# Split queries and keys kept on chip with masked key copies; shifted position scores added on VectorE

## The chip, the cores and the metric

The kernel runs on all 8 cores of one Trainium2 chip. Each core computes 4 of the 32 sequences (batches) on its own; no data passes between cores. The metric is the device time in microseconds of the slowest core.

## The reference

`x` is 32 x 128 x 256 f32, `ctx` has the same shape. Four gated residual steps follow each other:

```
x = x + tanh(g0) * cross(layernorm(x), ctx)          # 16 heads of 16, queries from x, keys and values from ctx, biases
x = x + tanh(g1) * ragged(layernorm(x))              # own layernorm with weight and bias, 8 heads of 32;
                                                     # the four slices of 32 tokens use 256, 128, 64, 32 input features
x = x + tanh(g2) * (layernorm(x) * decayed running sum of ctx*ctx)   # factor 0.9 per token
x = x + tanh(g3) * block(layernorm(x))               # block: relative attention, then mixture of experts
```

The relative attention (16 heads of 16) adds a position score to each query-key score:

```
ac = einsum("bihd,bjhd->bhij", q, k)
bd = einsum("bihd,phd->bhip", q, p)[i, i - j + S - 1]      # shifted by the row
att = softmax((ac + bd) * scale)
```

The experts: 32 of hidden size 128, a router that takes the 4 best of 32 by a sigmoid, `sum_e gate_e * (relu(x2 @ keys_e) @ values_e)`.

## The kernel before

Everything of a core's 4 batches stays in SBUF. `SEQUENCE` lists 12 steps: cross for batches 0 to 3, ragged for 0 to 3, relative for 0 to 3. The engines follow an order that a planner (`timetable()`) makes when the kernel is built: each stage (`qk`, `high`, `low`, `store`, `load`, `scores`, `max`, `exp`, `transpose`, `copy_pT`, `values` and so on) has a cost in ns, inputs, and an urgency from the longest way to the end, shifted by a hand-set `HASTE` per step. Each engine then issues its stages in that order, in order, with semaphore waits. SP holds nearly all DMAs in one such queue.

**Scores.** TensorE multiplies in f16, so queries and keys are split in a high part (ScalarE, `high_parts`, L893 to L901) and a low part (VectorE, `low_parts`, L1080 and L1085), both in `qk_parts`. A product needs three terms: high-high, high-low, low-high. With heads of only 16 or 32 rows, the kernel stacks the terms along the 128 rows: `store_parts` (L537 to L542) writes the parts to `qk_scratch` in HBM in three DMAs, twice over, and `load_stack` (L550) reads them back as `qk_stack`, in which a head has its terms below each other. Then `scores` (L748) is one small matmul per head: 128 query columns by 128 key columns, four heads to a bank (a unit). A cross or relative step has 4 units, a ragged one 2. All 12 steps go this way. `qk_parts` and `qk_scratch` have two slots each, `qk_stack` three.

**Softmax of a unit.** `maxima` (L1093) takes four negated maxima from the bank in one VectorE reduction; `exps` (L920) has four ScalarE activations with an accumulated sum each; `transposes` (L758), `copy_pT` (L1099 on VectorE or L927 on ScalarE) and `values` (L769) follow. A score bank is free for the next unit when the exponentials are done.

**Position scores.** For each relative unit TensorE multiplies stacked queries by the stacked position table (`rel_products`, L734), ScalarE copies the rows (L912), `store_rel` (L555) writes them to `rel_scratch` in HBM, `load_shifted` (L565) reads them back with a row stride one short, into `rel_shifted` (`bd` in the code). `scores` first multiplies `bd` by the identity in f32 into the bank (L746, two records a unit), then adds the four head products to it.

**Experts.** 16 chunks of 2 experts. SP stages the f32 weights in four buffers (L530, L531), GpSimd scales them (L627), ScalarE takes the high part (L952), GpSimd the low part (L634), all from about 35 us on between the attention's work. The 32 expert pairs `q` run for group 0 (batches 0 and 1, 16 pairs) and group 1 (batches 2 and 3). A pair is `hidden` (L831, 12 matmuls of 256 columns), `hidden_high` on ScalarE (L972), `hidden_low` on VectorE (L1157), `outputs` (L852, two times 6 matmuls) and four additions on VectorE (L1170). Group 0 starts when the relative step of batch 1 is done, and then mixes with the relative steps of batches 2 and 3. Other lines named below: projections L684, normalization L1016, `stats` L1006 and L1008, constants L998.

Of the kernel before, what the change touches and what calls it, by code (L numbers as in the profile page):

```python
# [36 lines left out]
STACKS = 3  # L37
CHUNK = 2
# [116 lines left out]
def timetable():  # L155
# [33 lines left out]
    for n in range(STEPS):  # L189
# [19 lines left out]
        add("act", "high", n, 0, 530 if rel else 1000, [("qk", n, 0), ("store", n - 2, 0)])  # L209
        add("dve", "low", n, 0, 670 if rel else 1050, [("high", n, 0)], frees=3)  # L210
        add("sp", "store", n, 0, 1950, [("low", n, 0), ("load", n - 2, 0)], moves=1460, last=360)
        add("sp", "load", n, 0, 500, [("store", n, 0), ("scores", n - STACKS, units(n - STACKS) - 1)], moves=1460)
# [8 lines left out]
        for u in range(units(n)):  # L221
            k = unit_index(n, u)
            if rel:
# [7 lines left out]
                add("sp", "rel_load", n, u, 450, [("rel_store", n, u), ("scores", *four)], moves=730)  # L231
# [25 lines left out]
    for c in range(CHUNKS):  # L257
        free = [("split_low", c - STAGES, 1)] + ([("decayed_copy", B - 1, 0)] if c == STAGES - 1 else [])
        add("sp", "stage", c, 0, 1400, free, moves=1100, last=360)
        for i in range(2):  # L260
            add("pool", "scale", c, i, 1120, [("stage", c, 0)])
            add("act", "split_high", c, i, 530, [("scale", c, i)])
            add("pool", "split_low", c, i, 1120, [("split_high", c, i)])
# [91 lines left out]

def norm_index(i, n):

    return sum(kind(j) >= min(i, RELATIVE) for j in range(n + 1))
# [25 lines left out]
def build(nc, a, out):  # L384
    with ExitStack() as ctx:
# [40 lines left out]
        parts, stack = sb("qk_parts", [P, 2, 2, 2, KT * S], F16), sb("qk_stack", [P, STACKS, 2, GROUPS, KT, S], F16)  # L426
# [12 lines left out]
        vst = [sb(f"vals_staged{i}", [P, CHUNK, D]) for i in range(STAGES - 1)] + [ctxn[:, 2:4]]  # L439
        x2p = [sb(f"x2T_{part}", [P, KT, B * S], F16) for part in ("hi", "lo")]  # L440
        hT = [[sb(f"hT{i}_{part}", [P, B * S], F16) for part in ("hi", "lo")] for i in range(2)]
# [36 lines left out]
        qk_done, qk_hi, qk_split, parts_stored, stack_loaded = sem("qk_done"), sem("qk_hi"), sem("qk_split"), sems("parts_stored", 2), sems("stack_loaded", STACKS)  # L478
        v_done, v_copied = sem("v_done"), sem("v_copied")
# [18 lines left out]
        with nc.Block() as block:  # L498
            @block.sync
            def _(sp):  # L500
# [32 lines left out]
                def store_parts(n):  # L533

                    if n >= 2:
                        sp.wait_ge(stack_loaded[(n - 2) % STACKS], 16 * ((n - 2) // STACKS + 1))
                    sp.wait_ge(qk_split, n + 1)  # L537
                    q, k = qk_scratch[n % 2][0], qk_scratch[n % 2][1]
                    sp.dma_start(k.rearrange("p (i j) w -> p i (j w)", i=2),
                                 parts[:, n % 2, 1].rearrange("p j w -> p (j w)").unsqueeze(1).to_broadcast([P, 2, 2 * KT * S])).then_inc(parts_stored[n % 2], 16)  # L540
                    for j in range(2):
                        sp.dma_start(q[:, j:TERMS:2], parts[:, n % 2, 0]).then_inc(parts_stored[n % 2], 16)  # L542

                def load_stack(n):

                    if n >= STACKS:
                        sp.wait_ge(scores_done, unit_index(n - STACKS + 1, 0))
                    sp.wait_ge(parts_stored[n % 2], 48 * (n // 2 + 1))
                    src = bass.AP(qk_scratch[n % 2], 0, [[D, P], [32 * TERMS * D, 2 * GROUPS], [1, D]])
                    sp.dma_start(stack[:, n % STACKS].rearrange("p q u k s -> p (q u) (k s)"), src).then_inc(stack_loaded[n % STACKS], 16)  # L550
# [6 lines left out]
                def load_shifted(n, u):  # L557
# [4 lines left out]
                    if b:  # L562
                        sp.wait_ge(scores_done, unit_index(step(RELATIVE, b - 1), u) + 1)
# [95 lines left out]
            def _(pe):  # L659
# [61 lines left out]
                def half(n, p):  # L721

                    return slice(0, P) if kind(n) == RAGGED else slice(p * (P // 2), (p + 1) * (P // 2))

                def rel_products(n, h):
# [4 lines left out]
                    if h == 0:  # L730
                        pe.wait_ge(stack_loaded[n % STACKS], 16 * (n // STACKS + 1))
                    wait(pe, rel_copied, j)
                    for i, (r, t, p, head) in enumerate(members(n, h // 2)[2 * (h % 2):2 * (h % 2) + 2]):
                        ins = nc.tensor.matmul(bF[:, i * RELP:(i + 1) * RELP], stack[half(n, p), n % STACKS, 0, r, t, :], pos[half(n, p), r, t, :], start=True, stop=True)  # L734
                    ins.then_inc(rel_done, 1)

                def scores(n, u):
                    k = unit_index(n, u)
                    pe.wait_ge(stack_loaded[n % STACKS], 16 * (n // STACKS + 1))

                    wait(pe, probs_ready, last_in_bank(score_bank, k) + 1)
                    rel = kind(n) == RELATIVE
                    if rel:

                        pe.wait_ge(rel_loaded[u], 16 * (batch(n) + 1))
                        nc.tensor.matmul(banks[score_bank(k)][:], m["ident"], bd[:, u].rearrange("p h s -> p (h s)"), start=True, stop=False)  # L746
                    for i, (r, t, p, h) in enumerate(members(n, u)):
                        ins = nc.tensor.matmul(banks[score_bank(k)][:, i * S:(i + 1) * S], stack[half(n, p), n % STACKS, 0, r, t, :], stack[half(n, p), n % STACKS, 1, r, t, :],  # L748
                                               start=not rel, stop=not rel or i == 3)
# [488 lines left out]
```

## Time and profile before

| | |
|---|---|
| median of 3 runs | 302.76 us (298.95 to 303.38) |
| span of the profiled execution, slowest core | 300.6 us (cores: 289.5 to 300.6) |
| median of cores 0 to 3, granted clock | 292.1 us, 0.940 |
| median of cores 4 to 7, granted clock | 293.9 us, 0.926 |
| TensorE matmul, busy share | 81% |
| VectorE | 68% |
| ScalarE | 50% |
| GpSimd | 36% |
| DMA | 41.58 MB, 138 GB/s in the mean |

The page gives the profiled execution's span, from the first to the last instruction, and no device time of its own beside it; the timed runs lie around it. Busy times are from the slowest core. Matmuls are pipelined, so the mean duration of one is longer than the distance to the next. The granted clock is the share of its full speed that TensorE was given. An idle time is put down to what ended it.

### The profile page before, as it was taken

The numbers are of one execution on the slowest core, as the hardware profiler recorded it, in microseconds if no ns is written. First come the engines' busy times: TensorE is split into PE (matmuls) and PEld (weight loads), VectorE is DVE, ScalarE is ACT, GpSimd is POOL, SyncE is SP. The second block draws the span as 40 slices with busy tenths as digits, with TensorE's granted clock in tenths as the row PEclk, the third lists the DMA queues.
The fourth block names the chain that finished last, engine by engine and source line by source line (L and its number), as shares of the span: only waits on it lengthen the run. The fifth ranks groups of instructions, "written<-read, shape, count | busy, mean of one in ns | idle before, by whom it ended". The sixth has DMA issues, their size and how long they took to land.

```text
span 300.6 us, 5867 instructions; the slowest of 8 cores (289.5 to 300.6 us)
## 1 busy us (share of the span) xinstructions
PE 242.0 (81%) x1880; PEld 176.9 (59%) x1880; DVE 205.3 (68%) x548; ACT 150.9 (50%) x543; POOL 107.2 (36%) x155
## 2 busy tenths in 40 slices
PE   0456794997764668749978997999999999999994
PEld 0445562766553547316434546577766779788883
DVE  1343685897879784943732484767677899988886
ACT  2033993888965556535954675543464333221220
POOL 3143127786795776783755142000000020000000
PEclk9979999899999897966975895999999999999999
DMA  5888899522889655899995366242331000100001
GB/s 96 228 244 257 245 222 271 161 72 77 198 274 262 168 145 159 237 258 226 261 273 128 105 175 176 75 137 70 105 108 37 2 0 3 35 2 0 2 3 35
DMA packets 57629, 41.58 MB, mean 138 GB/s; under 512 B 2944, under 2 KB 56448, under 8 KB 57472
## 3 DMA queue, kind: packets, MB, share of 16 engines
q1 hardware_dynamic: 57168, 41.13, 49.9%
q8 instruction: 16, 0.26, 0.4%
q14 instruction: 13, 0.11, 0.2%
q10 hardware_dynamic: 432, 0.08, 0.1%
HBM read 25.47 MB, written 15.73 MB: 137 GB/s over the span
## 4 chain that ended last, share of the span: by engine, by line
PE 51%; DMA 21%; DVE 14%; issue 5%; SPq 3%; ACT 3%; POOL 1%; DVEq 0%; ACTq 0%
PE bank L831 13%; PE bank L852 11%; PE bank L684 7%; DMA rel_shifted<-rel_scratch 5%; PE bank L746 5%; DMA qk_stack<-qk_scratch 5%; PE bank L758 4%; DMA rel_scratch<-rel_rows 4%; DMA ctxT<-in_ctxT 3%; DMA relative_weights<-in_relative_weights 3%; PE bank L748 3%; DVE t L1170 2%; PE bank L769 2%; PE bank L784 2%; PE bank L711 1%
## 5 line engine op out<-in xcount | busy, mean ns | idle before, releaser
L920 ACT ACTIVATE probs<-bank,neg_max 128x128 f32<-128x128 f32 x160 | 56.3, 368 | 23.7 <-DVE neg_max L1093 20.6
L1170 DVE SCALAR_TENSOR_TENSOR t<-bank,gate,t 128x256 f32<-128x256 f32 x124 | 53.1, 476 | 10.3 <-PE bank L852 8.0
L1093 DVE TENSOR_REDUCE neg_max<-bank 128x4 f32<-128x512 f32 x40 | 27.2, 685 | 27.2 <-PE bank L748 23.4
L972 ACT ACTIVATE hT_hi<-bank 128x512 f16<-128x512 f32 x32 | 19.1, 598 | 51.4 <-PE bank L852 36.3
L604 POOL TENSOR_TENSOR var<-mean_var,eps 128x1 f32<-128x1 f32 x28 | 6.9, 247 | 89.0 <-DVE mean_var L1008 88.6
L852 PE MATMUL bank<-vals_hi,hT_hi 128*128 128x256 f16 x128 | 35.0, 273 | 1.2 <-DVE t L1170 0.7
L852 PE MATMUL bank<-vals_hi,hT_lo 128*128 128x256 f16 x128 | 34.9, 273 | 0.0
L852 PE MATMUL bank<-vals_lo,hT_hi 128*128 128x256 f16 x128 | 34.9, 273 | 0.0
L920 ACT ACTIVATION_READ_ACCUMULATOR probs<-bank,neg_max 128x1 f32 x160 | 33.1, 207 | 0.0
L912 ACT ACTIVATE rel_rows<-bank 128x512 f32<-128x512 f32 x32 | 19.1, 598 | 18.9 <-DMA rel_scratch<-rel_rows 11.4
L758 PE MATMUL bank<-shape_constants,probs 128*128 128x128 f32 x160 | 26.1, 292 | 0.5 <-ACT probs L920 0.3
L748 PEld LDWEIGHTS bank<-qk_stack 64*128 64x128 f16 (+1 forms) x160 | 9.6, 99 | 28.2 <-issue 19.5
L1157 DVE SCALAR_TENSOR_TENSOR hT_lo<-bank,hT_hi 128x512 f16<-128x512 f32 x32 | 21.8, 683 | 5.2 <-ACT hT_hi L972 5.2
L831 PE MATMUL bank<-x2T_hi,keys_hi 128*128 128x256 f16 x128 | 25.0, 277 | 0.4 <-DVE hT_lo L1157 0.4
L831 PE MATMUL bank<-x2T_lo,keys_hi 128*128 128x256 f16 x128 | 24.9, 277 | 0.0
L831 PE MATMUL bank<-x2T_hi,keys_lo 128*128 128x256 f16 x128 | 24.8, 276 | 0.0
L748 PE MATMUL bank<-qk_stack 64*128 64x128 f16 (+1 forms) x160 | 16.1, 229 | 8.8 <-DMA qk_stack<-qk_scratch 7.3
L746 PE MATMUL bank<-rel_shifted,shape_constants 128*128 128x512 f32 x32 | 20.2, 717 | 1.5 <-DMA rel_shifted<-rel_scratch 1.5
L758 PEld LDWEIGHTS bank<-shape_constants,probs 128*128 128x128 f32 x160 | 18.3, 146 | 4.4 <-issue 2.0
L734 PE MATMUL bank<-pos_stack,qk_stack 64*128 64x256 f16 x64 | 13.3, 290 | 8.5 <-ACT rel_rows L912 7.6
L769 PE MATMUL bank<-probsT,v 128*32 128x128 f32 x320 | 16.3, 286 | 4.6 <-DVE probsT L1099 4.4
L1099 DVE COPY probsT<-bank 128x512 f32<-128x512 f32 x28 | 19.0, 682 | 1.2 <-PE bank L769 0.8
(132 smaller groups left out, 503.1 us busy)
## 6 DMA issues: line engine op xcount, KB each, us to landing
rel_scratch<-rel_rows SPq DMA_DIRECT2D x16, 512.0 KB, 4.5
qk_stack<-qk_scratch SPq DMA_DIRECT2D x12, 512.0 KB, 6.7
rel_shifted<-rel_scratch SPq DMA_DIRECT2D x16, 256.0 KB, 4.3
qk_scratch<-qk_parts SPq DMA_DIRECT2D x12, 256.0 KB, 2.8
qk_scratch<-qk_parts SPq DMA_DIRECT2D x24, 128.0 KB, 2.9
keys_staged<-in_keys SPq DMA_DIRECT2D x24, 128.0 KB, 4.7
vals_staged<-in_values SPq DMA_DIRECT2D x12, 256.0 KB, 5.4
cross_weights<-in_cross_weights SPq DMA_DIRECT2D x2, 512.0 KB, 10.2
```

Source lines behind the costliest of these rows:

```text
L684: ins = nc.tensor.matmul(ps[:, t, :], w[:, k, t * P:(t + 1) * P], src[:, k, :], start=(k == 0), stop=(k == KT - 1))
L746: nc.tensor.matmul(banks[score_bank(k)][:], m["ident"], bd[:, u].rearrange("p h s -> p (h s)"), start=True, stop=False)
L748: ins = nc.tensor.matmul(banks[score_bank(k)][:, i * S:(i + 1) * S], stack[half(n, p), n % STACKS, 0, r, t, :], stack[half(n, p), n % STAC ...
L758: ins = nc.tensor.transpose(banks[pT_bank(k)][:, i * S:(i + 1) * S], pr[:, k % 2, i, :], m["ident"])
L769: ins = nc.tensor.matmul(psY[32 * r:32 * r + 32, t, :], v[:, b, p, t * P + 32 * r:t * P + 32 * r + 32], prT[:, k % 2, i, :], start=(p == 0 ...
L831: ins = nc.tensor.matmul(banks[hidden_bank(q)][:, j * width:(j + 1) * width], keys[kp][:, k, CHUNK * c + j, :], x2p[xp][:, k, group * widt ...
L852: ins = nc.tensor.matmul(banks[bank][:, t * D:(t + 1) * D], hT[q % 2][hp][:, j * width + t * P:j * width + (t + 1) * P], vals[vp][:, e, :] ...
L912: nc.scalar.activation(relrow[:, u % 2, 2 * i:2 * i + 2, :], bF[:].rearrange("p (h r) -> p h r", h=2), ACT.Copy).then_inc(rel_copied, 1)
L920: ins = nc.scalar.activation(pr[:, k % 2, i, :], banks[score_bank(k)][:, i * S:(i + 1) * S], ACT.Exp, bias=nmax[:, k % 2, i:i + 1], accum_ ...
L1093: nc.vector.tensor_reduce(nmax[:, k % 2], banks[score_bank(k)][:].rearrange("p (h s) -> p h s", h=4), AX, ALU.max, negate=True).then_inc(m ...
L1157: nc.vector.scalar_tensor_tensor(hT[q % 2][1][:], banks[hidden_bank(q)][:], 0.0, hT[q % 2][0][:], ALU.max, ALU.subtract).then_inc(h_ready, 1)
L1170: nc.vector.scalar_tensor_tensor(acc[:, b], part, own, acc[:, b], ALU.mult, ALU.add).then_inc(y_added, 1)
```

## The change

- Cross and ragged steps no longer store and reload. `mask` is a new VectorE stage: it copies a step's keys (high and low part, 512 f16 per row) once for each head of a block, multiplied by a column that is one on that head's rows and zero elsewhere. A cross step has two such stages of 4 copies, a ragged one has one of 4. The masks are made from the identity by two reductions at the start.
- Their `scores` are three matmuls of 512 columns over all 128 rows: high queries by masked high keys, high by low, low by high.
- The copies lie in memory that is used later: cross keys in `bd` and in two slots of `qk_stack`, ragged keys in the place of the last 8 experts' keys. So the first relative load waits for the last cross scores, and the high parts of the last 4 chunks wait for the last ragged scores. `hT` moves into `ctxT`; `qk_parts` has three slots.
- Relative steps keep store and reload. The identity product is gone. `maxima` waits for the reload, then per head adds bank and `bd`, writes the negated sum over `bd` and takes its minimum, which is the negated maximum. The exponentials read `bd` with scale -1. The bank is free after the maxima, the reload of the next batch waits for the exponentials.
- The planner has the new stages, costs and inputs; `HASTE` is unchanged.

```diff
+SLOTS = 3
+BLOCKS = 8
+FAR = 3.0e38
...
-        add("act", "high", n, 0, 530 if rel else 1000, [("qk", n, 0), ("store", n - 2, 0)])
+        user = n - SLOTS
+        add("act", "high", n, 0, 530 if rel else 1000, [("qk", n, 0)] + ([("store", user, 0) if kind(user) == RELATIVE else ("scores", user, units(user) - 1)] if user >= 0 else []))
...
+        for part in range((2, 1, 0)[layer]):
+            add("dve", "mask", n, part, 800, [("low", n, 0)] + ([("scores", n - 2, units(n) - 1)] if b >= 2 else []))
+        if rel:
...
-            add("pe", "scores", n, u, 1080 if rel else 240, [("load", n, 0), ("rel_load", n, u)] + ([("exp", *unit(user))] if user >= 0 else []))
-            add("dve", "max", n, u, 600, [("scores", n, u)])
+            operands = ("load", n, 0) if rel else ("mask", n, u % 2 if layer == CROSS else 0)
+            add("pe", "scores", n, u, 240 if rel else 700, [operands] + ([("max" if kind(unit(user)[0]) == RELATIVE else "exp", *unit(user))] if user >= 0 else []))
+            add("dve", "max", n, u, 1150 if rel else 600, [("scores", n, u), ("rel_load", n, u)] + ([("exp", *unit(k - 2))] if k >= 2 else []))
...
                     if b:
-                        sp.wait_ge(scores_done, unit_index(step(RELATIVE, b - 1), u) + 1)
+                        sp.wait_ge(probs_ready, unit_index(step(RELATIVE, b - 1), u) + 1)
...
+                def terms(n, u):
+
+                    slot, (t, p) = batch(n) % 2, (u // 2, u % 2) if kind(n) == CROSS else (u, 0)
+                    cols = slice(t * S, (t + 1) * S)
+                    for i, j in ((0, 0), (0, 1), (1, 0)):
+                        if kind(n) == CROSS:
+                            own = cross_keys[slot][:, p::2, j, cols]
+                        else:
+                            own = ragged_keys[slot].rearrange("p k (g e) s -> p k g (e s)", g=2)[:, :, :, (2 * j + t) * S:(2 * j + t + 1) * S]
+                        yield parts[:, n % SLOTS, 0, i, cols], own
...
+                    if user >= unit_index(step(RELATIVE, 0), 0):
+                        pe.wait_ge(max_ready, user + 1)
+                    else:
+                        wait(pe, probs_ready, user + 1)
+                    if kind(n) == RELATIVE:
+                        pe.wait_ge(stack_loaded[b % STACKS], 16 * (b // STACKS + 1))
+                        for i, (r, t, p, h) in enumerate(members(n, u)):
+                            ins = nc.tensor.matmul(bank[:, i * S:(i + 1) * S], stack[half(p), b % STACKS, 0, r, t, :], stack[half(p), b % STACKS, 1, r, t, :], start=True, stop=True)
+                    else:
+                        pe.wait_ge(keys_masked, masked_count(n, u))
+                        for i, (q, own) in enumerate(terms(n, u)):
+                            ins = nc.tensor.matmul(bank[:], q, own, start=(i == 0), stop=(i == 2))
...
+                        if kind(n) == RELATIVE:
+                            ins = nc.scalar.activation(pr[:, k % 2, i, :], bd[:, u, i], ACT.Exp, scale=-1.0, bias=nmax[:, k % 2, i:i + 1], accum_out=sums[:, b, h:h + 1])
...
+                def mask_keys(n, part):
+
+                    b = batch(n)
+                    if b == part == 0:
+                        dve.wait_ge(masks_set, 2)
+                    dve.wait_ge(qk_split, n + 1)
+                    if b >= 2:
+                        dve.wait_ge(scores_done, unit_index(n - 1, 0))
+                    own = parts[:, n % SLOTS, 1].rearrange("p i w -> p (i w)")
+                    for r in range(GROUPS):
+                        if kind(n) == CROSS:
+                            dst, mask = cross_keys[b % 2][:, 2 * r + part].rearrange("p i w -> p (i w)"), cross_masks[:, 2 * r + part:2 * r + part + 1]
+                        else:
+                            dst, mask = ragged_keys[b % 2][:, r // 2, 4 * (r % 2):4 * (r % 2) + 4].rearrange("p e s -> p (e s)"), ragged_masks[:, r:r + 1]
+                        ins = nc.vector.tensor_scalar(dst, own, mask, None, ALU.mult)
+                    ins.then_inc(keys_masked, 1)
...
+                    if kind(n) == RELATIVE:
+
+                        dve.wait_ge(rel_loaded[u], 16 * (batch(n) + 1))
+                        for i in range(4):
+                            ins = nc.vector.tensor_tensor_reduce(bd[:, u, i], banks[score_bank(k)][:, i * S:(i + 1) * S], bd[:, u, i], -1.0, FAR, ALU.add, ALU.min, nmax[:, k % 2, i:i + 1])
+                        ins.then_inc(max_ready, 1)
+                        return
```

## Rows read from the trace of the kernel before

**Rows 1.** The page: its header and the busy time of each engine.
```profile
span 300.6 us, 5867 instructions; the slowest of 8 cores (289.5 to 300.6 us)
...
PE 242.0 (81%) x1880; PEld 176.9 (59%) x1880; DVE 205.3 (68%) x548; ACT 150.9 (50%) x543; POOL 107.2 (36%) x155
```

**Rows 2.** Stretches: bounds, length, busy PE, PEld, DVE, ACT, POOL, clock, DMA share, GB/s.
```profile
28.60:50.00 21.40, 17.86 (x172) 12.47 (x172) 13.79 (x34) 17.50 (x84) 6.45 (x9) 1.00 0.94 256
50.00:130.00 80.00, 55.71 (x450) 41.86 (x450) 65.81 (x180) 52.48 (x210) 60.81 (x86) 0.94 0.66 180
130.00:170.00 40.00, 33.98 (x164) 18.19 (x164) 14.10 (x37) 23.67 (x81) 22.52 (x27) 0.70 0.81 218
170.00:186.20 16.20, 13.46 (x95) 8.68 (x93) 11.36 (x32) 11.51 (x40) 5.43 (x6) 0.86 0.55 158
186.20:243.00 56.80, 56.41 (x475) 40.01 (x476) 41.44 (x98) 24.75 (x83) 0.89 (x2) 0.98 0.26 75
...
258.80:293.70 34.90, 34.90 (x320) 31.29 (x321) 30.44 (x68) 7.76 (x13) 0.00 (x0) 1.00 0.03 9
```

**Rows 3.** Chain of waits, two pieces of the experts: start, length, engine and line.
```profile
258.78 1.47 PE bank L852 x12
260.25 1.31 PE bank L831 x12
```

**Rows 4.** Chain of waits from the first low parts to the first scores.
```profile
16.45 0.87 DVE qk_parts L1085 x3
...
21.63 6.91 DMA qk_stack<-qk_scratch
...
28.59 0.41 PE bank L748 x8
```

**Rows 5.** Timeline: low parts and first scores of ragged batch 0.
```profile
62.61 1.11 DVE L1085 SCALAR_TENSOR_TENSOR qk_parts<-bank,cols,qk_parts 128x128 f16<-128x128 f32 x4
...
72.16 0.40 PE L748 MATMUL bank<-qk_stack 128*128 128x128 f16 x4
```

**Rows 6.** Timeline: scalar forms in SBUF, and a split on GpSimd.
```profile
18.95 0.35 DVE L998 TENSOR_SCALAR rows<-rows,tanh_gates 128x256 f32<-128x256 f32 x1 [1.00 <-DMA shape_constants<-in_fixed]
19.22 0.35 DVE L999 TENSOR_SCALAR shape_constants<-shape_constants,tanh_gates 128x256 f32<-128x256 f32 x1
...
84.80 0.40 DVE L1016 TENSOR_SCALAR xn<-t,mean_var,rstd 128x256 f32<-128x256 f32 x1
...
98.15 1.23 DVE L1016 TENSOR_SCALAR xn<-aux_all,mean_var,rstd 128x256 f32<-128x256 f32 x1
...
98.08 1.15 POOL L634 TENSOR_TENSOR vals_lo<-vals_staged,vals_hi 128x512 f16<-128x512 f32 x1
```

**Rows 7.** Chain of waits through the relative attention of batches 0 and 1.
```profile
124.95 8.97 DMA rel_shifted<-rel_scratch
...
134.06 2.04 PE bank L746 x2
...
168.81 1.05 PE bank L746 x2
```

**Rows 8.** Groups by line and shape: count, busy us, mean ns of one.
```profile
L920 ACT ACTIVATION_READ_ACCUMULATOR probs<-bank,neg_max 128x1 f32 x160 | 33.1, 207 | 0.0
L1093 DVE TENSOR_REDUCE neg_max<-bank 128x4 f32<-128x512 f32 x40 | 27.2, 685 | 27.2 <-PE bank L748 23.4 <-issue 3.6
...
L746 PE MATMUL bank<-rel_shifted,shape_constants 128*128 128x512 f32 x32 | 20.2, 717 | 1.5 <-DMA rel_shifted<-rel_scratch 1.5
...
L1085 DVE SCALAR_TENSOR_TENSOR qk_parts<-bank,cols,qk_parts 128x128 f16<-128x128 f32 x32 | 9.0, 342 | 7.0 <-ACT qk_parts L901 6.9
```

**Rows 9.** Identity products (L746) alone, in the mixed stretch: PE and PEld busy.
```profile
186.20:243.00 56.80, 7.65 (x14) 2.09 (x14) 0.98 0.26 75
```

**Rows 10.** Reload of shifted scores: idle time of TensorE before L746, and landing.
```profile
  DMA rel_shifted<-rel_scratch: 1.5, 2
...
DMA to landing us min/median/max: 2.7/4.3/9.0
```

More of the change, by code:

```diff
@@ L208, in timetable @@
         add("pe", "qk", n, 0, 1800, [("input_copy", n, 0), ("scale_queries", 0, 0), ("scale_wq", layer, 0)], takes=3)
-        add("act", "high", n, 0, 530 if rel else 1000, [("qk", n, 0), ("store", n - 2, 0)])
+        user = n - SLOTS
+        add("act", "high", n, 0, 530 if rel else 1000, [("qk", n, 0)] + ([("store", user, 0) if kind(user) == RELATIVE else ("scores", user, units(user) - 1)] if user >= 0 else []))
         add("dve", "low", n, 0, 670 if rel else 1050, [("high", n, 0)], frees=3)
-        add("sp", "store", n, 0, 1950, [("low", n, 0), ("load", n - 2, 0)], moves=1460, last=360)
-        add("sp", "load", n, 0, 500, [("store", n, 0), ("scores", n - STACKS, units(n - STACKS) - 1)], moves=1460)
+        for part in range((2, 1, 0)[layer]):
+            add("dve", "mask", n, part, 800, [("low", n, 0)] + ([("scores", n - 2, units(n) - 1)] if b >= 2 else []))
+        if rel:
+            early = [("load", n - 2, 0)] if b >= 2 else []
+            add("sp", "store", n, 0, 1950, [("low", n, 0)] + early, moves=1460, last=360)
+            add("sp", "load", n, 0, 500, [("store", n, 0), ("scores", n - STACKS, units(n - STACKS) - 1) if b >= STACKS else ("scores", step(CROSS, B - 1), 3)], moves=1460)
         add("pe", "v", n, 0, 950, [("input_copy", n, 0)] + ([fetched("relative_vo")] if rel else []), takes=3)
@@ L261, in timetable @@
             add("pool", "scale", c, i, 1120, [("stage", c, 0)])
-            add("act", "split_high", c, i, 530, [("scale", c, i)])
+            add("act", "split_high", c, i, 530, [("scale", c, i)] + ([("scores", step(RAGGED, B - 1), 1)] if (c + 1) * CHUNK > E - 2 * GROUPS else []))
             add("pool", "split_low", c, i, 1120, [("split_high", c, i)])
@@ L439, in build @@
         vst = [sb(f"vals_staged{i}", [P, CHUNK, D]) for i in range(STAGES - 1)] + [ctxn[:, 2:4]]
+        cross_masks, ragged_masks = sb("cross_masks", [P, BLOCKS]), sb("ragged_masks", [P, GROUPS])
+        per_block = lambda flat, blocks: flat.rearrange("p (g i w) -> p g i w", g=blocks, i=2)
+        cross_keys = [per_block(bd[:].rearrange("p u h s -> p (u h s)").bitcast(F16), BLOCKS), per_block(stack[:, 0:2].rearrange("p n q u k s -> p (n q u k s)"), BLOCKS)]
+        ragged_keys = [keys[i][:, :, E - 2 * GROUPS:] for i in range(2)]
         x2p = [sb(f"x2T_{part}", [P, KT, B * S], F16) for part in ("hi", "lo")]
-        hT = [[sb(f"hT{i}_{part}", [P, B * S], F16) for part in ("hi", "lo")] for i in range(2)]
+        hT = [[ctxT[:, 2 * i + part].rearrange("p k s -> p (k s)").bitcast(F16) for part in range(2)] for i in range(2)]
         sel, rest, gate, top = sb("sel", [P, B, E]), sb("rest", [P, B, E]), sb("gate", [P, B, E]), sb("top", [P, B, 8])
@@ L747, in scores @@
-                    for i, (r, t, p, h) in enumerate(members(n, u)):
-                        ins = nc.tensor.matmul(banks[score_bank(k)][:, i * S:(i + 1) * S], stack[half(n, p), n % STACKS, 0, r, t, :], stack[half(n, p), n % STACKS, 1, r, t, :],
-                                               start=not rel, stop=not rel or i == 3)
+                    k, b = unit_index(n, u), batch(n)
+                    user, bank = last_in_bank(score_bank, k), banks[score_bank(k)]
+                    if user >= unit_index(step(RELATIVE, 0), 0):
+                        pe.wait_ge(max_ready, user + 1)
+                    else:
+                        wait(pe, probs_ready, user + 1)
@@ L890, in high_parts @@
                         act.wait_ge(bq_scaled, 2)
-                    wait(act, parts_stored[n % 2], 48 * (n // 2))
+                    if n >= SLOTS:
+                        if kind(n - SLOTS) == RELATIVE:
+                            b = batch(n - SLOTS)
+                            act.wait_ge(parts_stored[b % 2], 48 * (b // 2 + 1))
+                        else:
+                            act.wait_ge(scores_done, unit_index(n - SLOTS + 1, 0))
                     act.wait_ge(qk_done, n + 1)
@@ L896, in high_parts @@
                         for i, ps in enumerate((psQ, psK)):
-                            ins = nc.scalar.activation(parts[:, n % 2, i, 0].rearrange("p (k s) -> p k s", k=KT), ps, ACT.Copy)
+                            ins = nc.scalar.activation(parts[:, n % SLOTS, i, 0].rearrange("p (k s) -> p k s", k=KT), ps, ACT.Copy)
                     else:
@@ L900, in high_parts @@
                             for t in range(KT):
-                                ins = nc.scalar.activation(parts[:, n % 2, i, 0, t * S:(t + 1) * S], ps[:, t, :], ACT.Identity, bias=bias[:, t:t + 1])
+                                ins = nc.scalar.activation(parts[:, n % SLOTS, i, 0, t * S:(t + 1) * S], ps[:, t, :], ACT.Identity, bias=bias[:, t:t + 1])
                     ins.then_inc(qk_hi, 1)
@@ L1078, in low_parts @@
                         for i, ps in enumerate((psQ, psK)):
-                            hi, lo = (parts[:, n % 2, i, part].rearrange("p (k s) -> p k s", k=KT) for part in range(2))
+                            hi, lo = (parts[:, n % SLOTS, i, part].rearrange("p (k s) -> p k s", k=KT) for part in range(2))
                             ins = nc.vector.tensor_tensor(lo, ps, hi, ALU.subtract)
```

60 lines of the change are left out of this document (32 added, 28 removed).

## The prediction

> **What bounds the kernel now.** I read the per-core spans first (no die stands apart), then the page, the busy time by stretches, the chain of waits, the grouped instructions and single stretches of the timeline. All sums are made against the profiled span of 300.6 us [rows 1]; the median of the three timed runs is 302.76 us, 2.2 us more, and I add those 2.2 us at the end.
>
> TensorE is busy 81% of the span [rows 1], but not evenly. The stretches [rows 2] show four regimes.
> - 28.6 to 130 us, cross and ragged attention with the start of the relative one. From 50 to 130 VectorE is busy 65.8 of 80 us (82%), TensorE 55.7, GpSimd 60.8, ScalarE 52.5. No engine is full, but VectorE has least room.
> - 130 to 186.2 us, relative attention of batches 0 and 1. VectorE is busy only 25.5 of 56.2 us. DMA is at 0.81 of its engines in the first 40 us, and TensorE is granted 0.70 of its clock there. The chain alternates between store-and-reload of the position scores and slow TensorE work.
> - 186.2 to 243 us, expert group 0 mixed with relative attention of batches 2 and 3. TensorE is busy 56.4 of 56.8 us, VectorE 41.4.
> - 258.8 to 293.7 us, experts only, TensorE busy throughout. Two pieces of the chain, 1.47 and 1.31 us, are the two halves of one expert pair; pairs follow at about 2.6 us [rows 3]. Nothing in the change touches this rate.
>
> So the end is: start of the experts (186.2), plus 114.4 us in which TensorE is busy nearly throughout. The change can move the start of the experts and thin out the mixed stretch.
>
> **Part A: queries and keys stay on chip (cross, ragged).** Removed for each of eight steps: three stores, one reload, four issues on SP, and a trip in the chain. For the first step the low parts end at 17.3 us and the first scores start at 28.59: 11.3 us, of which 6.9 are the reload [rows 4]. For the first ragged step the low parts end at 63.7 and scores start at 72.16: 8.4 us [rows 5].
>
> Added: mask instructions on VectorE, 8 per cross step and 4 per ragged step, 48 in all, each 128x512 f16 from SBUF to SBUF. No such row exists. Nearest is a scalar multiply of 128x256 f32 in SBUF: 0.35 us long, and the next one starts 0.27 us later [rows 6]. I take 0.27 us as the lower bound (twice the elements at half the bytes each) and the reduction of 512 elements at 0.685 us [rows 8] as the upper bound without contention. But the same SBUF-to-SBUF scalar form is 0.40 us at 84.80 and 1.23 us at 98.15, where GpSimd has a 1.15 us split running [rows 6]. So a mask next to GpSimd work may take up to about 1.1 us. GpSimd is 76% busy from 50 to 130, where the ragged masks fall, and 30% before 50, where most cross masks fall. I take 0.27 for the 32 cross masks and 0.6 for the 16 ragged ones: 8.6 + 9.6 = 18 us of VectorE. Bounds: 48 x 0.27 = 13 us, and 48 x 1.1 = 53 us.
>
> The rule that speaks against this change is in the Trainium skill, SBUF — State Buffer, its rules on the shared port pair: a VectorE instruction in a two-port mode and a GpSimd instruction exclude each other for the whole of one. By that rule a run of masks beside the weight splits would cost about 1.2 us each, the trace agrees with its 0.40 against 1.23, and the sum would shift towards the third rival below.
>
> Scores themselves: four small matmuls end 0.40 us after they start [rows 5], and what follows overlaps part of it, so I count 0.25. The new form is three of 512 columns. Six matmuls of 256 columns take 0.66 us in the experts (1.31 for twelve [rows 3]), so 512 columns are 0.22 and three are 0.66. This adds 0.4 us x 24 units = 10 us on TensorE, spread over a stretch with 24 us of TensorE room from 50 to 130 alone. I cost it at nothing, covered by that room; without cover it is 10 us.
>
> What is the latency worth? Two trips of about 10 and 8 us lie on the chain of batch 0, less 1.1 us of masks each: 16 us at most. Against this stands VectorE's room. From 28.6 to 130 it works 13.8 + 65.8 = 79.6 us. With 18 us more that is 98 us, and it would start some 10 us earlier, at about 18.6. At today's 82% it would need 119 us and end at 138, later than 130. At 92%, which it nearly keeps in the densest expert stretch (30.4 of 34.9 us is 87%), 106 us, ending at 125. The order favours batches 0 and 1, which decide when experts start, and VectorE is idle for over half of 130 to 186 and can finish batches 2 and 3 there. I take -7 us, between 0 and -16.
>
> **Part B: shifted position scores on VectorE, batches 0 and 1.** Removed: the f32 product with the identity ahead of each unit. It has 32 records of 717 ns for 16 units [rows 8]; in the chain it takes six pieces between 134.06 and 169.86, the first 2.04 and the last 1.05, together 8.6 us [rows 7]. It is long here because the granted clock is 0.70 [rows 2]. Added: the reduction of 0.685 us becomes four combined add-and-minimum instructions over 128 elements. Nearest is a two-input VectorE instruction of 128x128 from PSUM: 342 ns, four in 1.11 us [rows 5, 8]. If each also carries an accumulator read as ScalarE's does (207 ns [rows 8]), it is 4 x 0.48 = 1.9. Bounds 1.1 and 1.9; I take 1.4, so +0.7 us a unit, four units of the chain: +2.8. The exponentials read SBUF instead of PSUM; I leave their price unchanged. Part B: -8.6 + 2.8 = -6 us.
>
> Also the wait for the shifted scores moves from TensorE's queue to VectorE's. Behind it on TensorE stood the projections of the next batch and the next position products; these now run early. Behind it on VectorE stand norms, copies of transposed probabilities and, later, the experts' low parts and additions. The reload lands late here: 8.97 us [rows 7]. The load also has to wait for the exponentials of the batch before, not its scores. The store ahead of the load covers that, so I cost it at nothing; uncovered it would be the maximum and the exponentials of one unit.
>
> **Part C: the mixed stretch.** Seven of the sixteen identity products fall into 186.2 to 243 and cost 7.65 us there [rows 9], in a stretch where TensorE is full. VectorE gets 7 x 0.7 = 4.9 us more on 41.4, over a stretch of about 50 us: 93% busy. That is tight, so part of the gain is lost. I take -5, between 0 and -7.65.
>
> Sum: 300.6 - 7 - 6 - 5 = 282.6 us span, plus 2.2 = 284.8. I predict 285 us.
>
> **Rivals.**
> 1. The latency is cashed in fully: A is -16, B -7, C -7. Time 302.8 - 30 = 273, range 267 to 276. For it: VectorE's room after 130. Against: 82% before it. Chance 0.2.
> 2. Masks and additions eat the gain in the first stretch: masks collide with GpSimd at 1.1 us, A becomes +3 to -1, C shrinks to -3, B -5. Time 302.8 - 5 = 298, range 292 to 301. For it: the 1.23 us row. Chance 0.25.
> 3. Slower: VectorE stands in front of a late reload in the mixed stretch. Today TensorE waited only 1.5 us for it [rows 10], but the reload takes 4.3 us in the median, up to 9.0, and the order is made for a quicker landing. Each us that a reload is late stops the experts' low part and additions, on which TensorE now runs 2.6 us a pair. The gain of 18 us is used up when the eight mixed units wait 2.3 us each; at the 4.3 us landing they cost 34 us: 302.8 - 18 + 34 = 319. For it: the queue is in order. Against: after 186 DMA is at only 0.26, and the store runs well ahead. Chance 0.1.
>
> **How the numbers follow.** The forecast (276 to 292) has chance 0.45. Two per cent is about what a measurement of this kernel can tell from no change: 296.7 and 308.8. Forecast and rival 1 are faster (0.65); of rival 2 about 0.1 is faster and 0.15 the same; of rival 3 0.01 is the same, 0.09 slower. That gives 0.75, 0.16, 0.09. The range that leaves out no more than 0.2 goes from 268 to 300: it leaves out rival 3, the lower end of rival 1 and the top of rival 2.
>
> **What would show it.** A: first scores start at 18 to 20 us, not 28.6; masks read 0.27 to 0.35 us at 20 us and up to 1.1 beside GpSimd; VectorE is above 85% from 50 to 120.  B: no identity product; the granted clock from 120 to 170 is about as low as before; the experts start at 170 to 177. C: from their start to the end it is 107 to 111 us, not 114.4. It would be wrong if VectorE idles in the mixed stretch for the reload, if a mask takes over 0.7 us in the first 50 us, or if the store and reload of position scores, not TensorE, hold back batches 0 and 1, as then part B gives nothing.

## The result and the profile after

The change made the kernel slower: 314.66 us in the median of four runs (313.25 to 317.34) against 301.76 for the kernel before beside it, ratio 1.044 with a 95% interval of 1.034 to 1.054. The prediction was 285 (268 to 300), faster. Of every kernel some executions are slower, with a lower granted clock or one late core; medians below are over all runs, ratios over the undisturbed ones alone.

The page of the changed kernel, header, busy times and DMA:

```profile
span 311.5 us, 5888 instructions; the slowest of 8 cores (303.6 to 311.5 us)
...
PE 248.2 (80%) x1824; PEld 180.1 (58%) x1824; DVE 230.8 (74%) x710; ACT 152.4 (49%) x543; POOL 108.1 (35%) x155
...
DMA  4997000275622041486887866430054000100000
...
q1 hardware_dynamic: 42320, 32.74, 37.4%
```

The transfers did go: 41.13 MB on that queue before, 32.74 now, and DMA stands idle from 30 to 55 us. VectorE works 25.5 us more than in [rows 1], TensorE 6 us more.

Busy time by stretches (bounds, length, then PE, PEld, DVE, ACT, POOL with counts, granted clock, DMA share, GB/s); experts start at 200.6 here:

```profile
28.60:50.00 21.40, 17.87 (x128) 11.86 (x129) 14.80 (x35) 14.89 (x75) 6.45 (x6) 0.84 0.04 11
50.00:130.00 80.00, 59.67 (x410) 41.29 (x409) 69.27 (x180) 50.44 (x204) 56.42 (x79) 0.87 0.36 85
130.00:170.00 40.00, 30.30 (x155) 18.39 (x154) 19.02 (x85) 19.82 (x60) 22.83 (x31) 0.66 0.78 220
170.00:200.60 30.60, 22.09 (x144) 12.91 (x143) 19.37 (x90) 21.27 (x74) 7.55 (x9) 0.70 0.64 190
200.60:257.40 56.80, 55.43 (x482) 42.03 (x481) 44.30 (x144) 25.43 (x83) 0.89 (x2) 0.92 0.21 62
...
269.60:304.50 34.90, 34.87 (x320) 31.27 (x321) 30.50 (x68) 7.76 (x13) 0.00 (x0) 1.00 0.03 9
```

Against [rows 2]: in 34.9 us of experts alone TensorE is as busy as before, with the same 320 matmuls. From the experts' start to the end it is 111 us instead of 114.4. All of the loss lies ahead of the experts, which start 14 us later on this core. Each profile is that of the slowest core; in the median of the eight cores the experts start at 198.2 us instead of 177.9, 20 us later. VectorE is at 87% from 50 to 130 (82% before), and the granted clock there is 0.87 instead of 0.94.

Where the delay begins is in the timeline. In the changed kernel, the first scores and maxima, the value projection of cross batch 0, and its end:

```profile
17.32 1.92 PE L786 MATMUL bank<-rel_shifted,qk_parts 128*128 128x512 f16 x6
...
21.30 2.84 DVE L1152 TENSOR_SCALAR qk_stack<-qk_parts,cross_masks 128x512 f16<-128x512 f16 x4
24.07 0.68 DVE L1167 TENSOR_REDUCE neg_max<-bank 128x4 f32<-128x512 f32 x1
...
33.73 1.03 PE L735 MATMUL bank<-cross_weights,ctxT 128*128 128x256 f32 x4
...
52.17 0.48 DVE L1194 SCALAR_TENSOR_TENSOR x_all<-bank,tanh_gates,x_all 128x256 f32<-128x256 f32 x1
...
100.59 0.42 DVE L1197 TENSOR_TENSOR x_all<-x_all,y 128x256 f32<-128x256 f32 x1
```

The same points in the kernel before: value projection and end of cross batch 0, end of ragged batch 0.

```profile
28.93 1.13 PE L711 MATMUL bank<-cross_weights,ctxT 128*128 128x256 f32 x4
...
43.05 0.47 DVE L1120 SCALAR_TENSOR_TENSOR x_all<-bank,tanh_gates,x_all 128x256 f32<-128x256 f32 x1
...
89.10 1.30 DVE L1123 TENSOR_TENSOR x_all<-x_all,y 128x256 f32<-128x256 f32 x1
```

The first scores start at 17.3, 11.3 us earlier than in [rows 4], as planned. But cross batch 0 ends at 52.6, 9 us later. Its first maximum waits in VectorE's queue behind constants, whose transfer lands at 19.1, and behind low parts and masks of batch 1, until 24.07. Its value projection stands behind scores of batch 1 on TensorE until 33.73. The lead of 11 us is gone before the first step ends, and the lag of 9 us has grown to 10.6 us at the end of ragged batch 0. In the median of the eight cores it is 9 us at the first point, 13 at the second and 20 at the experts' start. So the delay begins in the first step, and more than half of it comes behind.

### The profile page after: what moved, and what is told of

Its sections match the earlier page's. It is cut to its first block, busy times and chain, and to the rows that moved or that the text cites. A ratio compares the mean times of both kernels' runs of the same rounds, so it can differ in the third digit from the quotient of the medians.

```text
span 311.5 us, 5888 instructions; the slowest of 8 cores (303.6 to 311.5 us)
## 1 busy us (share of the span) xinstructions
PE 248.2 (80%) x1824; PEld 180.1 (58%) x1824; DVE 230.8 (74%) x710; ACT 152.4 (49%) x543; POOL 108.1 (35%) x155
## 3 DMA queue, kind: packets, MB, share of 16 engines
q1 hardware_dynamic: 42320, 32.74, 37.4%
## 4 chain that ended last, share of the span: by engine, by line
PE 43%; DVE 24%; DMA 11%; issue 9%; ACT 8%; SPq 2%; POOL 1%; DVEq 0%; ACTq 0%
PE bank L868 13%; PE bank L889 11%; PE bank L708 5%; DMA shape_constants<-in_fixed 4%; DVE qk_stack L1152 3%; DVE neg_max L1167 3%; PE bank L795 3%; PE bank L821 2%; DVE t L1244 2%; ACT probs L965 2%; PE bank L769 2%; DMA rel_scratch<-rel_rows 2%; DMA qk_stack<-qk_scratch 2%; ACT probs L963 2%; DMA rel_shifted<-rel_scratch 2%
## 5 line engine op out<-in xcount | busy, mean ns | idle before, releaser
L889 PE MATMUL bank<-vals_hi,ctxT 128*128 128x256 f16 x256 | 49.7, 277 | 1.0 <-DVE t L1244 0.5
L1019 ACT ACTIVATE ctxT<-bank 128x512 f16<-128x512 f32 x32 | 19.1, 597 | 57.8 <-PE bank L889 36.4
L965 ACT ACTIVATE probs<-bank,neg_max 128x128 f32<-128x128 f32 x96 | 33.9, 368 | 23.4 <-DVE neg_max L1167 20.3
L889 PE MATMUL bank<-vals_lo,ctxT 128*128 128x256 f16 x128 | 35.4, 276 | 0.0
L1231 DVE SCALAR_TENSOR_TENSOR ctxT<-bank,ctxT 128x512 f16<-128x512 f32 x32 | 21.9, 684 | 10.2 <-ACT ctxT L1019 10.1
L889 PEld LDWEIGHTS bank<-vals_hi,ctxT 128*128 128x128 f16 x256 | 25.5, 100 | 6.5 <-issue 2.4
L963 ACT ACTIVATE probs<-rel_shifted,neg_max 128x128 f32<-128x128 f32 x64 | 24.8, 392 | 1.3 <-DVE neg_max L1164 0.7
L1164 DVE CUSTOM_DVE_ANT_0 rel_shifted<-bank,rel_shifted 128x128 f32<-128x128 f32 x64 | 14.7, 286 | 12.8 <-DMA rel_shifted<-rel_scratch 12.3
L965 ACT ACTIVATION_READ_ACCUMULATOR probs<-bank,neg_max 128x1 f32 x96 | 19.8, 206 | 0.0
L806 PE MATMUL bank<-probsT,v 128*32 128x128 f32 x320 | 17.3, 310 | 1.2 <-DVE yT L1185 0.6
L658 POOL TENSOR_TENSOR vals_lo<-vals_staged,vals_hi 128x512 f16<-128x512 f32 x12 | 14.1, 1174 | 10.9 <-ACT vals_hi L999 10.9
```

The source lines that it names most:

```text
L889: ins = nc.tensor.matmul(banks[bank][:, t * D:(t + 1) * D], hT[q % 2][hp][:, j * width + t * P:j * width + (t + 1) * P], vals[vp][:, e, :] ...
L963: ins = nc.scalar.activation(pr[:, k % 2, i, :], bd[:, u, i], ACT.Exp, scale=-1.0, bias=nmax[:, k % 2, i:i + 1], accum_out=sums[:, b, h:h ...
L965: ins = nc.scalar.activation(pr[:, k % 2, i, :], banks[score_bank(k)][:, i * S:(i + 1) * S], ACT.Exp, bias=nmax[:, k % 2, i:i + 1], accum_ ...
L1019: nc.scalar.activation(hT[q % 2][0], banks[hidden_bank(q)][:], ACT.Relu).then_inc(h_hi, 1)
L1231: nc.vector.scalar_tensor_tensor(hT[q % 2][1], banks[hidden_bank(q)][:], 0.0, hT[q % 2][0], ALU.max, ALU.subtract).then_inc(h_ready, 1)
```

## Experiments

Three theories. Price: the masks fill VectorE. Order: the planner, fed with the new costs but the old haste values, issues the stages in a worse order, above all in the first steps. Third: the relative half costs. In every run the kernel before ran beside it; the ratio is against that. Its own median moved between 298.9 and 301.8 us from one session to the next, so a difference of 2 us between runs of two sessions says little.

**One half each.** The relative half alone: the kernel before with

```diff
-            add("dve", "max", n, u, 600, [("scores", n, u)])
+            add("dve", "max", n, u, 1150 if rel else 600, [("scores", n, u), ("rel_load", n, u)] + ([("exp", *unit(k - 2))] if k >= 2 else []))
...
-                        nc.tensor.matmul(banks[score_bank(k)][:], m["ident"], bd[:, u].rearrange("p h s -> p (h s)"), start=True, stop=False)
```

and `maxima`, `exps` and the bank's wait as in the change.

> The kernel before with the relative half of the change alone: identity product gone, shifted scores added on VectorE, exponentials from SBUF. Cross and ragged steps store and reload as before. Theory 1 (price: the masks fill VectorE) and theory 2 (order: the new plan delays batch 0 and leaves queues waiting) both put the loss on the other half, so this is 292 to 298 us against 301.8. Theory 3 (the relative half itself costs) says 303 or more.

Measured: 294.88 us in the median of five runs against 298.86: one of 287.23, and four from 294.70 to 297.06. No interval is given. The profiled run is the one of 287.23, so its rows flatter this half. Its chain of waits at the start of the experts, its stretches and its wait for the reload:

```profile
175.84 2.56 PE bank L831 x12
```

```profile
130.00:175.60 45.60, 37.75 (x226) 22.64 (x227) 26.09 (x131) 33.30 (x109) 24.44 (x28) 0.69 0.82 232
175.60:230.00 54.40, 53.07 (x485) 40.66 (x485) 43.45 (x150) 27.75 (x93) 3.16 (x4) 0.96 0.28 81
```

```profile
DVE rel_shifted L1100 <- DMA rel_shifted<-rel_scratch: 9.4, 7, 3.1
```

Experts start 10.6 us earlier than in [rows 2] and take 110 us to the end instead of 114.4. The slowest core of the kernel before starts its experts late, though: in the median of the eight cores it is 173.6 us instead of 177.9, 4.3 us earlier, and 109.8 us to the end instead of 114.2. So this half gains in both places that parts B and C named, and the third theory falls. The on-chip half alone is the changed kernel with the same edit taken back:

> The changed kernel with the relative half taken back: masked keys on chip, but identity product on TensorE and one reduction per unit. Theories 1 and 2: the loss of 13 us and the gain that the relative half would have had, 316 to 322 us. Theory 3: about 302.

Measured: 316.49 against 298.86, ratio 1.052 (1.036 to 1.069). The loss is the on-chip half's.

**The order of before, all instructions of after.** `timetable()` is that of the kernel before, and then

```diff
+    order["sp"] = [key for key in order["sp"] if not stored(key)]
...
+    for n in range(2 * B):
+        for part in range((2, 1)[kind(n)]):
+            behind = [("low", n, 0)] + ([("max", n - 2, units(n) - 1)] if batch(n) >= 2 else []) + ([("mask", n, 0)] if part else [])
+            dve.insert(max(dve.index(key) for key in behind) + 1, ("mask", n, part))
```

> The changed kernel's instructions, all of them, but every engine issues them in the order of the kernel before (its plan, costs and inputs), the cross and ragged stores and reloads struck out of SP's queue and each mask set right behind its low parts, or behind the maxima that free its slot. Theory 2: the loss goes, 288 to 300 us. Theory 1: VectorE's work is the same, 308 to 316 us.

Measured: 301.68 against 298.86, ratio 1.010 (1.002 to 1.018). The same instructions in the old order take 13 us less than in the new one. It does not reach the 288 to 300 that was expected. The same for the on-chip half alone:

> The on-chip half alone (identity product and reduction as before) in the order of the kernel before. The relative half was worth some 4 us or more alone. If it is worth the same here, this is 305 to 309 us against 301.7 for both halves in that order, and the on-chip half costs 6 us or more against the kernel before even in its order. If the relative half is worth nothing here, 301 to 303.

Measured: 306.04 against 300.0, ratio 1.025 (1.004 to 1.047). So the relative half is worth some 4 us here too, and the on-chip half costs about 6 us even in the old order, with an interval from 1 to 14.

**The price of the masks.** Each mask instruction covers 64 of its 512 columns; the rest of the copies is filled with zeros once, by GpSimd at the start, so seven eighths of the masked keys are left out and the scores are not the reference's. A first form of this edit, without the filling, gave no time.

```diff
-                        ins = nc.vector.tensor_scalar(dst, own, mask, None, ALU.mult)
+                        ins = nc.vector.tensor_scalar(dst[:, 0:64], own[:, 0:64], mask, None, ALU.mult)
```

> The changed kernel in its own order, each mask instruction cut to 64 of its 512 columns; seven eighths of the masked keys are left at zero, filled once by GpSimd at the start (some 5 us of GpSimd while it is idle), so scores are not the reference's. Price theory (masks fill VectorE, 26.6 us of it in the profile): 300 us or less against 315. Order theory: what VectorE sheds is idle behind other waits, 308 to 314.

Measured: 310.26 against 300.0, ratio 1.043 (1.028 to 1.058). The median is 4.4 us less than with full masks, the ratio nearly the same as the 1.044 there. But an eighth of the columns is not an eighth of the time. Mask groups with full masks (busy us, mean ns of one), and then with short ones:

```profile
L1152 DVE TENSOR_SCALAR qk_stack<-qk_parts,cross_masks 128x512 f16<-128x512 f16 x16 | 9.8, 673 | 0.0
...
L1152 DVE TENSOR_SCALAR rel_shifted<-qk_parts,cross_masks 128x512 f16<-128x512 f16 x16 | 6.4, 466 | 0.1
```

```profile
L1158 DVE TENSOR_SCALAR rel_shifted<-qk_parts,cross_masks 128x64 f16<-128x64 f16 x16 | 6.3, 498 | 0.2
...
L1158 DVE TENSOR_SCALAR qk_stack<-qk_parts,cross_masks 128x64 f16<-128x64 f16 x16 | 5.2, 391 | 0.0
```

All 48 together fall only from 26.6 to 19.4 us of VectorE, not by seven eighths. In the old order:

> As the short masks, but in the order of the kernel before, where the full masks gave 301.7 us. If the masks' price on VectorE is what keeps the on-chip half from gaining in a good order, this is 288 to 295 us. If the wider score products or the lost clock are, it stays at 299 to 302.

Measured: 299.75 against 300.0, ratio 1.003 (0.996 to 1.011), 2 us less than with full masks, not 7 to 14. The masks fall from 20.9 to 14.2 us here. Then, besides, only one of the three score products is kept:

```diff
-                        for i, (q, own) in enumerate(terms(n, u)):
-                            ins = nc.tensor.matmul(bank[:], q, own, start=(i == 0), stop=(i == 2))
+                        for i, (q, own) in enumerate(list(terms(n, u))[:1]):
+                            ins = nc.tensor.matmul(bank[:], q, own, start=True, stop=True)
```

> As the short masks in the order of the kernel before (299.75 us), and each cross or ragged unit keeps one of its three score products of 512 columns, so the low terms are left out too and the scores are not the reference's. It takes some 0.43 us x 24 = 10 us off TensorE before 130 us. If wider products are what is left of the on-chip half's cost, 293 to 296 us; if it is the order's fit, 298 to 301.

Measured: 299.21 against 298.88, ratio 1.004 (0.998 to 1.010). The wider products cost nothing that shows in this order, as predicted. Taking 7 us of masks off VectorE gave at most 4.4 us in the new order and 2 in the old one; what the 14 to 19 us that stayed cost is not shown by these runs. What speaks against price as the main cause is the order: 13 us of the loss go with all masks at full length.

**Other haste values, no other edit.** The values were chosen so that the plan gets shorter. For the changed kernel:

```diff
-HASTE = [-5000, 0, 0, -2000, -5000, 0, 5000, 2000, 5000, 0, 0, 0]
+HASTE = [1000, 0, 0, -2000, -5000, 0, 2000, 0, -2000, 2000, 20000, 0]
```

> The changed kernel with other hand-set haste values per step (cross batch 0 from -5000 to 1000, relative batch 2 from 0 to 20000 and four others), chosen so that the plan's own length falls from 252.2 to 238.7 us, below the 243.3 of the kernel before. Order theory: 290 to 302 us against 315. Price theory: 308 us or more, as VectorE's work is unchanged.

Measured: 294.72 against 300.0, ratio 0.989 (0.973 to 1.004): 20 us less with the same instructions. Cross batch 0 and ragged batch 0 end here:

```profile
37.03 0.47 DVE L1194 SCALAR_TENSOR_TENSOR x_all<-bank,tanh_gates,x_all 128x256 f32<-128x256 f32 x1
...
88.81 0.68 DVE L1197 TENSOR_TENSOR x_all<-x_all,y 128x256 f32<-128x256 f32 x1
```

One value alone, cross batch 0 from -5000 to -3000:

> The changed kernel with one haste value altered: cross batch 0 from -5000 to -3000. The plan's own length falls from 252.2 to 243.3 us, most of it in the cross steps (the update of cross batch 0 at 35.5 instead of 38.0). If the loss is the order of the first steps, 303 to 308 us against 314.7. If the loss sits in the later steps, 311 or more.

Measured: 300.36 against 301.1, ratio 1.001 (0.997 to 1.006). One number takes 14 us off, more than the 7 to 12 that were expected. On the slowest core the end of cross batch 0 moves only from 52.6 to 50.4 (in the median of the cores from 52.8 to 47.3), but the steps interleave otherwise from there on, and the experts' first products come earlier (first and last start):

```profile
L868 PE MATMUL bank<-x2T_hi,keys_hi x128: 269/273/421, 184.9 to 290.3; 128*128 128x256 f16 x128
```

They start at 184.9, against 200.4 in the changed kernel. The other large value alone, relative batch 2 from 0 to 20000:

> The changed kernel with the other large step of the retuned values alone: relative batch 2 from 0 to 20000 (plan 252.2 to 250.1 us). It leaves the first steps as they are and brings batch 2 through ahead of batch 3 in the mixed stretch. If the order of the first steps is the loss, 309 to 313 us. If the mixed stretch is, 300 to 305.

Measured: 311.13 against 301.1, ratio 1.037 (1.021 to 1.053). So the loss hangs on the value of a first step and not on the large one of the mixed stretch. But the plan behind it changes with it: of the 18 us by which the experts then start earlier in the median of the cores, 5.5 are there at the end of cross batch 0, and which later exchanges give the rest was not taken apart.

**Controls: the other kernels with haste values chosen in the same way.**

> The kernel before with haste values chosen the same way (plan 243.3 to 241.2 us): what choosing alone brings. The gain on paper is 2 us, so 296 to 301 against 300. If it gains 5 us or more, the gain of the retuned full change was tuning and not the change.

Measured: 297.67 against 298.88, ratio 0.995 (0.988 to 1.001). The old values fitted the old kernel: choosing others brings 1 to 2 us.

> The on-chip half alone, haste values chosen for it (plan 256.1 to 241.5 us). The untuned one took 316.5. Order theory: 298 to 306. If keys on chip could pay in a fitting order, below 297.

Measured: 295.1 against 298.88, ratio 0.991 (0.987 to 0.995); 21 us less than with the old values, and below the 298 to 306 expected.

> The relative half alone, haste values chosen for its own plan as in the retuned run (plan 241.3 to 236.8 us; the largest step is relative batch 2 from 0 to 20000). If the on-chip half is worth nothing in any order, this is at or below the retuned full change (294.7), 284 to 292 us. If keys on chip pay once the order fits, it is slower than 294.7.

Measured: 291.64 against 298.88, ratio 0.981 (0.975 to 0.987). This is the fastest kernel of the study.

The plan's own length, a number that `timetable()` works out when the kernel is built, beside the measured time, and where three points lie in the profiled execution (medians of its eight cores): the end of cross batch 0, the end of ragged batch 0, the start of the experts. All in us.

| kernel | plan | time | cross 0 | ragged 0 | experts |
|---|---|---|---|---|---|
| on-chip half | 256.1 | 316.5 | 51.4 | 100.3 | 191.8 |
| changed | 252.2 | 314.7 | 52.8 | 101.8 | 198.2 |
| changed, relative batch 2 | 250.1 | 311.1 | 51.6 | 100.9 | 198.1 |
| before | 243.3 | 298.9 to 301.8 | 43.7 | 88.8 | 177.9 |
| changed, cross batch 0 | 243.3 | 300.4 | 47.3 | 93.2 | 180.2 |
| on-chip half, fitted | 241.5 | 295.1 | 37.0 | 84.4 | 177.7 |
| relative half | 241.3 | 294.9 | 42.8 | 86.7 | 173.6 |
| before, fitted | 241.2 | 297.7 | 42.1 | 87.8 | 181.1 |
| changed, fitted | 238.7 | 294.7 | 37.4 | 88.5 | 178.4 |
| relative half, fitted | 236.8 | 291.6 | 42.4 | 88.5 | 175.4 |
| changed, old order | | 301.7 | 46.3 | 97.5 | 186.4 |
| changed, old order, short masks | | 299.8 | 45.4 | 93.1 | 184.6 |

The plan is 54 to 63 us too short, but it ranks them nearly right. Its length rose by 9 us with the change: a sign that stood in the code.

## Why the prediction was wrong

**Regimes and the end's sum: held.** The end is the experts' start plus 107 to 116 us in every kernel (medians of the cores), and the experts' rate did not change.

**Part A, -7 us between 0 and -16: this step failed.** Its two removals were right: the first scores start 11.3 us earlier and 8.4 MB are gone. Its prices: the masks took 26.6 us of VectorE where 18 was assumed, inside the bounds of 13 and 53, and eight of those before 50 us took 0.73 us in the median, so one of its own signs of being wrong came. The wider products cost nothing visible, as said. What failed is the sentence that "the order favours batches 0 and 1". I took the order of the old trace for a given, though each cost, input and stage that the change touches goes into the plan that makes it. With operands ready at once, batches 0 to 3 compete in the cross steps, and haste values fitted to the waits of the reload hold batch 0 back; that one value of theirs, changed, gives 14 us back. With the same instructions the order moved the time by 13 us (old order) to 20 us (fitted values), and the loss was 13. The sum had no bound for this: a new order can lose as much as the whole latency.

And most of the latency did not show. In the best order found for the full change ragged batch 0 ends at 89.5 us, in the relative half with store and reload at 89.8, in the kernel before at 90.4. This is the relative half's row:

```profile
89.34 0.43 DVE L1133 TENSOR_TENSOR x_all<-x_all,y 128x256 f32<-128x256 f32 x1
```

Two trips of 11.3 and 8.4 us out of the chain move that point by at most 1 us on these cores. In the median of the cores the fitted on-chip half alone reaches it earlier, at 84.4 against 87.8 for the fitted kernel before. That the engines fill the wait with other batches' work is my reading of this; the masks weigh in the same stretch, and the two were not taken apart. Fitted against fitted, the on-chip half is 297.7 - 295.1 = 2.6 us faster without the relative half (1 us by the ratios), and 294.7 - 291.6 = 3.1 us slower with it (2 us by the ratios); the intervals overlap both times, so its worth is not told from nothing. The predicted window from 50 to 130 us was the right thing to look at: VectorE reached 87% there, between the 82 and 92% of the working. I should have taken 0, not -7.

**Part B, -6 us: right in kind, with the added price too high.** The relative half brought the experts forward by 4.3 us in the median of the cores of its profiled run, by 10.6 from slowest core to slowest core. The added instructions read, with their accumulator reads:

```profile
L1164 DVE CUSTOM_DVE_ANT_0 rel_shifted<-bank,rel_shifted x64: 275/286/292, 151.3 to 243.8; 128x128 f32<-128x128 f32 x64
L1164 DVE DVE_READ_ACCUMULATOR2_ANT neg_max<- x64: 75/83/85, 151.5 to 244.1; 128x1 f32 x64
```

Each read runs beside the next instruction. First and last row of one unit, from the changed kernel with the one haste value:

```profile
145.23 0.29 DVE L1164 CUSTOM_DVE_ANT_0 rel_shifted<-bank,rel_shifted 128x128 f32<-128x128 f32 x1 [1.46 <-DMA rel_shifted<-rel_scratch]
...
146.08 0.08 DVE L1164 DVE_READ_ACCUMULATOR2_ANT neg_max<- 128x1 f32 x1
```

So a unit takes 0.93 us, below the lower bound of 1.1 and the 1.4 taken: it adds 0.25 us to the 0.685 of the reduction, not 0.7. The timed gain of the whole half, 4.0 us in the median, is still less than the 11 that B and C add up to. Its fastest run, the profiled one, gains 8.7 us in the median of the cores (283.4 against 292.1); what holds the others back was not tried.

**Part C, -5 us: held.** 114.4 us became 111 in the changed kernel and 110 in the relative half. In the on-chip half, which keeps the identity product, it is 116.

**Rivals.** Rival 2 named masks beside GpSimd (the sentence on the shared ports means this one, though it says the third). Some are that slow, but the same masks in other orders cost no such loss. Rival 3 forecast slower, by a late reload in the mixed stretch. VectorE waited for the reload 12.3 us in five waits in the changed kernel, all of them before the experts start and none in the mixed stretch, and 9.4 us in the relative half, which is faster. So its sign was right by luck; its mechanism did not happen:

```profile
DVE rel_shifted L1164 <- DMA rel_shifted<-rel_scratch: 12.3, 5, 5.8
```

A last suspect was SP, which stands 32 us in one wait of the changed kernel, with DMA idle. The fitted kernel waits longer there and is 20 us faster. First the changed kernel's row, then the fitted one's:

```profile
SPq L552 <- PE bank L743: 32.4, 1, 32.4
```

```profile
SPq L552 <- PE bank L743: 43.9, 1, 43.9
```

What stays open: the order's loss was traced to one value of the first steps, not to a swap of two instructions. And of the 6 us that the on-chip half costs in the old order, 7 us less of masks give 2 and the wider products none; the 14 us of masks that stayed, and the new waits for the memory in which the copies lie, were not tried. That order was never made for it.

## What to carry to other kernels

Where a planner makes the order, a change to costs or inputs is two changes: run it once in the old order and once with refitted weights before judging it, and read the plan's own length first. A round trip through memory that stands in one batch's chain need not be worth its length when other batches have work: here 20 us of trips moved the time by 1 to 3 us at best. If two halves come in one change, measure them apart: here the relative half with fitted values is faster by 1.9% (1.3 to 2.5), and the on-chip half on top of it shows no further gain.

## What the runs showed of the hardware

The masks, minimum, median and maximum in ns, in the changed kernel:

```profile
L1152 DVE TENSOR_SCALAR rel_shifted<-qk_parts,cross_masks x16: 335/345/1124, 14.2 to 36.8; 128x512 f16<-128x512 f16 x16
...
L1152 DVE TENSOR_SCALAR keys_hi<-qk_parts,ragged_masks x8: 348/1123/1249, 74.9 to 98.8; 128x512 f16<-128x512 f16 x8
```

And one run of four of them beside GpSimd's splits:

```profile
74.92 2.94 DVE L1152 TENSOR_SCALAR keys_hi<-qk_parts,ragged_masks 128x512 f16<-128x512 f16 x4
75.30 1.26 POOL L658 TENSOR_TENSOR keys_lo<-ctx_squares,keys_hi 128x512 f16<-128x512 f32 x1 [0.87 <-ACT keys_hi L999]
76.51 1.20 POOL L658 TENSOR_TENSOR vals_lo<-ctx_squares,vals_hi 128x512 f16<-128x512 f32 x1
```

Alone, a mask of 512 f16 takes as long as 256 f32 did in [rows 6], 0.345 us; where GpSimd works beside it the median is three times that, while GpSimd's splits keep their 1.2 us. Not each mask of a run pays it: the four above take 2.94 us. And an eighth of the columns helps little: short masks read 0.23 us at their fastest and still up to 1.2 us. The Trainium skill, VectorE: DVE Perf Modes, its perf-mode tier table, puts a scalar operation on 16-bit data in SBUF at twice the elements per cycle of f32; the two equal durations agree. The exclusion on the shared port pair that the prediction cited from the Trainium skill, SBUF — State Buffer, agrees with 0.345 against 1.12 us.

The granted clock was lower than before: 0.87 from 50 to 130 us against 0.94, and 0.66 against 0.70 from 130 to 170. The changed kernel thus ran part of its longer front at the 1.2 GHz level. But the clock did not decide. The relative half has 0.88 from 50 to 130 and 0.69 from there to its experts, and is faster. The on-chip half had 0.92 over its span, the changed kernel 0.88 (means of the cores), and both were slow; fitted, the on-chip half had 0.96 and the relative half 0.89, and the second was the faster one.
